# Other slots for value groups, output turns, copies, key turns and splits in two sixteen-head cross-attentions

## The edit

Other numbers for slots.

No instruction is added or removed; 19 lines change a number, and with them the order on four engines. In words, for a batch (slot before, slot now):

| engine | step | before | now |
|---|---|---|---|
| PE | value groups | 7, 11, 15, 3 | 6, 10, 14, 2 |
| PE | output turn, second half of the batch before | 5 | 4 |
| PE | output turn, first half | 14 | 12 |
| PE | key turn | 6 | 7 |
| PE | turn of the attention output (x2) | 9 | 8 |
| ACT | key copy | 1 | 0 |
| ACT | output copies (second half, first half) | 4, 12 | 2, 10 |
| ACT | value copy, query copy | 4, 5 | 5, 4 |
| DVE | row statistics | 3 | 0 |
| DVE | qmT copy | 14 | 13 |
| DVE | addition to the rows (x2) | 13 | 11 |
| DVE | normalising the first half | 15 | 14 |
| POOL | key split, query split | 2, 5 | 0, 3 |
| POOL | normalising rows | 6 | 7 |
| POOL | adding the output (x0), adding the bias to the rows (x2) | 8, 8 | 10, 1 |

```diff
...
-MIX_SLOT = 7
+MIX_SLOT = 6
...
-            if n == 2 and alive(b + 2):
+            if n == 0 and alive(b + 2):
                 pool_split_k(K, pool, s, h, b + 2)
-            if n == 5 and alive(b + 2):
+            if n == 3 and alive(b + 2):
                 if bias is not None:
-            if n == 6 and alive(b + 3):
+            if n == 7 and alive(b + 3):
                 pool_rows(K, pool, steps, s, b + 3, mask)
-            if n == 8 and alive(b - 1) and wo is None:
+            if n == 10 and alive(b - 1) and wo is None:
                 x = K.X[:, (b - 1) * S:b * S]
-            if n == 8 and alive(b) and wo is not None:
+            if n == 1 and alive(b) and wo is not None:
                 x = K.X[:, b * S:(b + 1) * S].rearrange("p (t d) -> p t d", t=T)
...
-            if n == 3 and 1 <= b + 3 < B:
+            if n == 0 and 1 <= b + 3 < B:
                 if more is not None and b + 3 == 1:
...
-            if n == 14 and alive(b + 1):
+            if n == 13 and alive(b + 1):
                 dve_take_qmT(K, dve, s, h, b + 1)
-            if n == 13 and alive(b - 1) and wo is not None:
+            if n == 11 and alive(b - 1) and wo is not None:
                 rows = K.X[:, (b - 1) * S:b * S].rearrange("p (t d) -> p t d", t=T)
-            if n == 15 and alive(b):
+            if n == 14 and alive(b):
                 dve_normalise_half(K, dve, steps, s, h, b, 0, None if wo is not None else tg)
...
-            if n == 1 and alive(c):
+            if n == 0 and alive(c):
                 act.wait_ge(s["kv_ps"].sem, s["kv_ps"].after(c))
-            if n == 4 and alive(b - 1):
+            if n == 2 and alive(b - 1):
                 act_take_outT(K, act, s, h, b - 1, 1)
-            if n == 4 and alive(c):
+            if n == 5 and alive(c):
                 if c >= 3:
...
-            if n == 5 and alive(c):
+            if n == 4 and alive(c):
                 act.wait_ge(s["q_ps"].sem, s["q_ps"].after(c))
...
-            if n == 12 and alive(b):
+            if n == 10 and alive(b):
                 act_take_outT(K, act, s, h, b, 0)
...
-            if n == 6 and alive(c):
+            if n == 7 and alive(c):
                 pe_turn_k(K, pe, s, h, c)
-            if n == 5 and alive(b - 1):
+            if n == 4 and alive(b - 1):
                 pe_turn_out_half(K, pe, s, h, b - 1, 1)
-            if n == 9 and alive(b - 1) and wo is not None:
+            if n == 8 and alive(b - 1) and wo is not None:
                 pe.wait_ge(s["kT"].sem, s["kT"].after(min(c, B - 1)))
...
-            if n == 14 and alive(b):
+            if n == 12 and alive(b):
                 pe_turn_out_half(K, pe, s, h, b, 0)
```

## The computation

```python
def _L0_xattn_ref(x, y, pad_mask, Wq, Wkv):
    q = (x @ Wq.T).reshape(B, N, H, d).transpose(0, 2, 1, 3)
    kv = (y @ Wkv.T).reshape(B, N2, 2, H, d).transpose(2, 0, 3, 1, 4)
    k, v = (kv[0], kv[1])
    attn = jnp.einsum('bhnd,bhmd->bhnm', q * scale, k)
    attn = jnp.where(pad_mask[:, None, :, None], attn, jnp.float32(-1000000000.0))
    attn = jax.nn.softmax(attn, axis=-1)
    out = jnp.einsum('bhnm,bhmd->bhnd', attn, v)
    return out.transpose(0, 2, 1, 3).reshape(B, N, C)

def _L2_xattn_ref(x, y, Wq, bq, Wkv, bkv, Wo, bo):
    q = (jnp.einsum('bld,ed->ble', x, Wq) + bq).reshape(b, l, h, dh)
    kv = (jnp.einsum('bmc,ec->bme', y, Wkv) + bkv).reshape(b, m, h, 2 * dh)
    k, v = (kv[..., :dh], kv[..., dh:])
    att = jax.nn.softmax(jnp.einsum('blhd,bmhd->blmh', q, k) * scale, axis=2)
    out = jnp.einsum('blmh,bmhd->blhd', att, v).reshape(b, l, d)
    return jnp.einsum('bld,ed->ble', out, Wo) + bo

x = x + jnp.tanh(g_xattn[0]) * _L0_xattn_ref(_layernorm(x, axis=-1), ctx_768, mask_BxS_bk0, L0_xattn_Wq, L0_xattn_Wkv)
...
x = x + jnp.tanh(g_xattn[2]) * _L2_xattn_ref(_layernorm(x, axis=-1), ctx_768, L2_xattn_Wq, L2_xattn_bq, L2_xattn_Wkv, L2_xattn_bkv, L2_xattn_Wo, L2_xattn_bo)
```

## Where the time went without the edit

| | us |
|---|---|
| median of 3 runs | 1318.54 |
| lowest, highest | 1314.64, 1321.22 |
| profiled execution | 1324.8 |
| its span in the trace | 1322.9 |
| a full batch of x0 | 15.89 |
| a full batch of x2 | 16.52 |

### Profiler output for the unedited kernel

The page is one execution under the profiler, slowest core; times in us unless marked ns, Lnnn a source line. Parts: engine busy times, 40 slices in busy tenths (PEclk is TensorE's granted clock), DMA queues, the critical chain, the costliest instruction groups (busy, mean ns, idle before and its releaser), DMA issues. The chain is left out here.

```text
span 1322.9 us, 23965 instructions
## 1 busy us (share of the span) xinstructions
PE 1108.9 (84%) x8579; PEld 722.6 (55%) x8579; DVE 738.8 (56%) x2378; ACT 590.2 (45%) x1245; POOL 652.8 (49%) x1227
## 2 busy tenths in 40 slices
PE   5999845789999987999978779998998979981983
PEld 2444313347777873455436634443686747671872
DVE  5788488456545426888533357883455544453333
ACT  1577735244555443667422117776322346431220
POOL 4344174586656358654233534443223378555453
PEclk9999956899999995999659958997998989965996
DMA  4100090000000002000006496000100000002663
GB/s 126 26 2 2 2 138 2 0 2 1 1 1 1 1 0 71 1 3 2 9 20 193 136 162 83 2 1 1 46 1 1 1 1 1 1 27 68 196 186 117
DMA packets 54874, 54.19 MB, mean 41 GB/s; under 512 B 9787, under 2 KB 45905, under 8 KB 54758
## 3 DMA queue, kind: packets, MB, share of 16 engines
q1 hardware_dynamic: 49702, 44.75, 15.8%
q0 software_dynamic: 3712, 6.35, 1.4%
q10 hardware_dynamic: 1344, 1.57, 0.3%
HBM read 31.99 MB, written 21.97 MB: 41 GB/s over the span
## 5 line engine op out<-in xcount | busy, mean ns | idle before, releaser
L537 DVE TENSOR_REDUCE x_minus_max<-banks 128x2 f32<-128x512 f32 x256 | 169.8, 687 | 53.3 <-PE banks L523 52.0
L545 ACT ACTIVATE x_probs<-banks 128x512 f32<-128x512 f32 x256 | 151.6, 600 | 87.5 <-PE banks L529 86.2
L523 PE MATMUL banks<-x_kT,x_qT 32*128 32x256 bf16 x512 | 103.7, 304 | 20.1 <-DVE x_minus_max L537 11.0
L529 PE MATMUL banks<-x_qT,x_kT 32*128 32x256 bf16 x512 | 98.4, 288 | 2.3 <-ACT x_probs L545 1.7
L1814 DVE CUSTOM_DVE_ANT_0 x_work<-banks,hide_later_keys 128x128 f32<-128x128 f32 (+1 forms) x256 | 79.8, 352 | 27.0 <-PE banks L1927 25.6
L1858 ACT ACTIVATE x_work<-banks 128x384 f32<-128x384 f32 x128 | 62.6, 495 | 59.7 <-PE banks L1933 59.1
L523 PEld LDWEIGHTS banks<-x_kT,x_qT 32*128 32x128 bf16 x512 | 28.4, 95 | 87.4 <-DVE x_minus_max L537 51.2
L1231 DVE TENSOR_REDUCE x_minus_max<-banks 128x2 f32<-128x512 f32 x64 | 43.2, 686 | 56.8 <-PE banks L1488 56.8
L562 PE MATMUL banks<-x_probs,x_v_with_ones 128*32 128x256 f32 x1024 | 73.0, 406 | 0.5 <-ACT x_probs L545 0.5
L3538 POOL DMA_INDIRECT f_returned_rows<-f_tile_out,f_tile_rows x46 | 45.3, 985 | 44.5 <-DVE f_tile_out L3469 32.3
L1518 PEld LDWEIGHTS banks<-x_v_with_one,x_probs 128*128 128x128 f32 x512 | 60.4, 192 | 5.6 <-issue 5.6
(11 more groups left out here) (614 smaller groups left out, 3022.8 us busy)
## 6 DMA issues: line engine op xcount, KB each, us to landing
f_sorted_rows<-f_row_without_home SPq DMA_DIRECT2D x10, 845.0 KB, 18.7
w_f_moe<-in_f_experts SPq DMA_DIRECT2D x11, 578.0 KB
f_sorted_rows<-f_row_without_home SPq DMA_DIRECT2D x5, 903.0 KB, 19.8
y_resident<-in_f_w SPq DMA_DIRECT2D x10, 384.0 KB
f_tile_rows<-f_sorted_rows SPq DMA_DIRECT2D x23, 130.0 KB
w_f_wg<-in_f_w SPq DMA_DIRECT2D x5, 384.0 KB
w_f_wu<-in_f_w SPq DMA_DIRECT2D x4, 384.0 KB
w_f_wd<-in_f_w SPq DMA_DIRECT2D x4, 384.0 KB
```

The costliest lines, as they stand in the source:

```text
L523: mm = nc.tensor.matmul(K.PS[:, SMAX0 + m % 2, t * S:(t + 1) * S], h["qT"][r, c % 3, g, t * P:(t + 1) * P], h["kT"][r, c % 3, g, :], start ...
L529: mm = nc.tensor.matmul(K.PS[:, ST0 + n % 2, t * S:(t + 1) * S], h["kT"][r, b % 3, g, t * P:(t + 1) * P], h["qT"][r, b % 3, g, :], start=T ...
L537: K.nc.vector.tensor_reduce(h["nm"][:, b % 2, :, n], K.PS[:, SMAX0 + n % 2, :].rearrange("p (t n) -> p t n", t=T), AX_X, ALU.max, negate=T ...
L545: K.nc.scalar.activation(h["p"][:, n % (2 * HG)], K.PS[:, ST0 + n % 2, :], ACT.Exp).then_inc(s["p"].sem, 1)
```

## A guess before measuring

TensorE was taken to pace full batches, its idle time being what can be won. Full batches 5.0 and 6.0, start-up 2.4 and wind-down 1.0 us made 14.4, 14 taken: 1304.5 from the median 1318.54, range 1297 to 1316.

## Measured

Faster: a run takes 1.5% less time than it did.

The changed kernel took 1295.72 us (median, 1294.97 to 1297.51), the kernel before, run beside it, 1319.88. The ratio is 0.9851, 95% interval [0.9811, 0.9890]: 1.5% faster, or 19.6 us (14.5 to 24.9). Forecast were 14 us and 1304.5. The bare medians lie 24.2 us apart; the ratio is what is read. The direction was right. How the time comes about was forecast only in part.

What follows compares the result with a forecast made beforehand.

Steps and rivals of the forecast that it cites:

- What bounds the kernel: Full batches of x0 and x2: TensorE paces both; only its idle time, 0.84 and 1.04 us, can be won.
- scaled gaps: TensorE's idle time per full batch, scaled by 0.32/0.24 because modelled ends lie late: 1.12 us (x0), 1.39 us (x2).
- Full batches: Five full-clock batches per layer: gaps plus lone pairs less new waits win 5.0 us in x0, 6.0 us in x2.
- the term of the lone pairs: Score pairs alone in a slot, back to back, start 0.20 us apart, not 0.32; one counted per batch, 0.12 us.
- the other signs: Profile after: no POOL wait in x2; attention-output turn waits 0.2 to 0.5 us; x0's first output turn waits for its copy.
- this wait: First pair of the next batch waiting for the qmT copy, 1.47 us idle at half clock; no gain at full clock.
- New waits: Per full batch: x2's attention-output turn waits 0.30 us for the key copy, x0's first output turn 0.25 for its copy.
- Start-up: Two half-clock batches per layer: qmT copy one slot earlier saves about 0.6 us each, 2.4 us in all.
- Wind-down: Batches without preparation: x0's second output turn wins 0.5 us twice, 1.0 us; x2 wins the same and pays it back, zero.
- VectorE taking over: Rival: VectorE, 88% busy, delivers maxima late; a third of the full-batch gain remains, 1312 us; chance 0.20.
- Blocked queues: Rival: copies waiting at queue heads hold up exps or maxima, losing 11.5 us, 1330 us; chance 0.08.
- More than forecast: Rival: lone pairs run free and new waits don't arise, 6 us further, 1298.5 us; chance 0.12.

Runs made afterwards that it cites:

- the second trace of the changed kernel: The changed kernel, nothing altered, measured and traced once more against the kernel before: ratio 0.9888, 14.7 us faster at 1312.2 us.
- the groups alone: Only value groups, output copies and turns, and normalising the first half moved, both layers, against the kernel before: ratio 0.9967.
- its two halves alone: Two kernels against the kernel before: only value groups, output copies, output turns and first-half normalising moved, 0.9967; only all other moves, 1.0037.
- x2 alone: New slots only in the fifth layer (x2), x0 keeping the old ones, against the kernel before: ratio 0.9891.
- the kernel without the query moves: The changed kernel with query, key, POOL and attention-output-turn moves back at old slots; ratio to the kernel before 0.9944.

## Afterwards

### Why the prediction was right, and where it was not

- *What bounds the kernel, "what can be won in a full batch is its idle time".* As a bound this step failed, though its scaled gaps came out. The waits that went are worth 1.47 us a batch in x2 (1.39 forecast) and 0.90 in x0 (1.12). But busy time itself fell by 1.11 us (x0) and 0.98 (x2): some of that is room behind the gaps, which the scaling counted, the rest are lone pairs and products in front of products. The span of a lone pair in the busy column holds room in which the next pair runs.
- *Full batches, 5.0 and 6.0 us.* Measured 6.7 and 9.0. Mis-sized was the term of the lone pairs: 0.12 a batch, measured 0.54 and 0.38, for several of them and not one. Products that now stand in front of products, 0.26 and 0.30, were no term of the sum. Both batches, 14.55 and 14.72, fall below the ranges given as signs (14.7 to 15.1, 15.1 to 15.5); the other signs came as stated.
- *VectorE's moves, "at full clock this wait is not among the gaps and gains nothing".* For the qmT copy that holds in the kernel before, whose gaps were listed, and the statistics were given no price. Left out of the changed kernel, VectorE's moves cost 0.90 and 0.77 us a batch: once the value groups move, TensorE arrives earlier and the statistics stand in the way. The same for the key and query moves: the sum gave them the two POOL waits of x2 and nothing else; without them x0 too loses 0.47. This does not change the sum, which is of all moves together, but its division among them was wrong.
- *New waits.* x2: 0.30 forecast, 0.22 measured as idle time and 0.29 from start to start, on the path with 0.18. x0: 0.25 forecast, 0.38 as idle time and 0.34 from start to start. The sum let every gap of x0 go; the wait of 0.23 us for VectorE's copy of the turned query stayed.
- *Start-up, 4 x 0.6 = 2.4 us.* VectorE's gain was right for the last start-up batch (0.63 and 0.66) and not for the one ahead of it (nothing in x0, half a microsecond lost in x2). The query and key moves, set at nothing, took back more than that (0.9 and 0.6). Before against after the start-up batches lose 0.3 us in x0 and 0.6 in x2.
- *Wind-down.* x0: 1.0 forecast, 0 measured (33.50, 33.54 to the next layer's first product): the output turn's wait of 1.19 us did fall to 0.38, and waits for exps took its place. x2: 0 forecast, and none that can be told from the clock.
- *Sum.* 15.7 - 0.9 is some 15 us against 14.4. That it came so near is partly luck: the full batches won 4.7 more than forecast, and the start-up and x0's wind-down 4.3 less. The first measurement says 19.6, the second 14.7.
- *Rivals.* VectorE taking over is what happens with the groups alone; with all parts in, x2 has no wait for a maximum left in the view. Blocked queues cost 0.22 to 0.38 us at two places, the new waits counted. The 2.27 us of VectorE's row addition show it standing, but nothing behind it paid: the next instruction on VectorE, the qmT copy, needed a product that started only afterwards, at 903.38. The maximum behind the statistics is the case in which something did pay. "More than forecast" named half of the reason rightly (lone pairs); that new waits don't arise was wrong. Its 1298.5 lies next to the first measurement, 1298.9 by the ratio; the second, 14.7 us, lies next to the forecast.

### What to carry to other kernels

Gaps listed from one trace are not independent prices: several engines are late by nearly the same amount, removing one lateness uncovers the next, and a set of moves is worth what it is worth together (here 1.34 us where its two halves alone gave 0.0 and 0.2). Busy time of a pipelined engine is no floor either; read the step from start to start for each pair of neighbours, and first compare the counts of products: a product without a record reads as a wait. And where a clock changes inside a stage, compare stretches at full clock, and take a second trace before a difference elsewhere is given to the edit.

### What the runs showed of the hardware

Score pairs that stand alone run beside each other. In x0 after, the first matmuls of two pairs (line 523, slots 11 and 12) start 0.01 us apart:

```profile
101.30 0.28 PE L523 MATMUL banks<-x_kT,x_qT 32*128 32x256 bf16 x1
...
101.31 0.28 PE L523 MATMUL banks<-x_kT,x_qT 32*128 32x256 bf16 x1
```

They use 32 of the 128 rows each, of different heads. The same kernel twice had its x0 products at full speed from 50.0 us and from 61.7, and x2's wind-down at a mean granted clock of 0.96 and of 0.79, 35.4 and 40.3 us. The granted-clock column ahead of the first rise in a trace can't be trusted for this. For x0's first full batch after, it reads 1.00 while pairs take 0.39 us:

```profile
40.16:61.91 21.75, 20.56 (x154) 9.24 (x153) 12.46 (x24) 11.40 (x21) 6.66 (x14) 1.00 0.03 11
```

Over all traces x2's wind-down follows its mean clock and not its slots: with the new ones 35.4 us at 0.96, 40.3 at 0.79, 44.1 at 0.70, 47.9 at 0.63, 49.4 at 0.58, with the old ones 42.1 at 0.76 and 41.3 at 0.75. x2's first full batch moves in the same way, 17.5 us at 0.70 in the second trace of the changed kernel, 21.3 at 0.50 with x2 alone. Three of the four at 0.70 or less have the shortest x2 batches (14.55 us), but the kernel without the query moves, with batches of 15.50, stands at 0.63 and 47.8 too. Whether denser work brings the lower level sooner stays open.
